# Four-bit feed-forward weights as whole numbers in one half-precision table with two product terms, the low-rank product kept apart and added in PSUM

**Profiler page.** How to read it: one execution, slowest core, us unless ns; L and a number is a source line. 1 busy time by engine, 2 the same in 40 slices (tenths; PEclk the granted TensorE clock), 3 DMA queues, 4 the chain that set the end, 5 groups by cost and what they waited for, 6 DMA issues and landing times.

```text
span 453.0 us, 11726 instructions; the slowest of 8 cores (447.2 to 453.0 us)
## 1 busy us (share of the span) xinstructions
PE 402.4 (89%) x4234; PEld 275.6 (61%) x4234; DVE 388.5 (86%) x834; ACT 321.4 (71%) x992; POOL 291.3 (64%) x282
## 2 busy tenths in 40 slices
PE   0384988599979999999999999999999999799876
PEld 0362677358845886578657865786578655655432
DVE  5879769999987998999899989998998969989461
ACT  1454659989995699569956996599658974997311
POOL 3975104756875777677767785778666756856861
PEclk9997689959998999999999999999999999999698
DMA  6986301352126322861246123622353332001201
GB/s 197 280 179 179 88 2 35 77 83 90 30 60 134 84 48 48 151 131 41 55 123 158 40 57 97 173 44 65 91 121 48 72 94 71 2 2 18 77 25 69
DMA packets 45897, 38.95 MB, mean 86 GB/s; under 512 B 29888, under 2 KB 30912, under 8 KB 45840
## 3 DMA queue, kind: packets, MB, share of 16 engines
q1 hardware_dynamic: 43872, 38.03, 34.2%
q0 software_dynamic: 416, 0.17, 0.3%
q10 hardware_dynamic: 1552, 0.01, 0.2%
HBM read 15.64 MB, written 4.19 MB: 44 GB/s over the span
## 4 chain that ended last, share of the span: by engine, by line
PE 70%; ACT 15%; DVE 7%; issue 3%; DMA 3%; POOL 0%; SPq 0%; ACTq 0%; DVEq 0%
PE wide L542 45%; PE ps_loc L588 6%; ACT prob L893 5%; PE ps_pt L573 5%; PE ps_prev L556 3%; PE ps_own L564 2%; DMA stage<-L_attn_qkv_w 2%; ACT lat_s L948 2%; ACT qk_f L921 2%; PE wide L744 1%; PE wide L668 1%; ACT prob L884 1%; DVE prob_t L1473 1%; PE wide L597 1%; DVE prob L1456 1%
## 5 line engine op out<-in xcount | busy, mean ns | idle before, releaser
L893 ACT ACTIVATE prob<-prob,ebias,scales 128x128 f32<-128x128 f32 x256 | 124.1, 486 | 2.1
L1217 POOL TENSOR_TENSOR prob<-prob,pinv 128x512 f32<-128x512 f32 x64 | 66.7, 1043 | 83.5 <-DVE pinv L1465 83.3
L542 PE MATMUL wide<-xT,wqk 128*128 128x256 f16 x768 | 92.9, 280 | 4.1 <-DVE wqk L397 4.1
L542 PEld LDWEIGHTS wide<-xT,wqk 128*128 128x128 f16 x768 | 76.6, 101 | 14.9 <-DVE wqk L397 4.1
L884 ACT ACTIVATE prob<-ps_prev 128x512 f32<-128x512 f32 x60 | 35.4, 590 | 45.1 <-PE ps_prev L559 45.1
L1149 POOL TENSOR_TENSOR qk_s<-qk_f,qk_s 128x512 f16<-128x512 f32 x32 | 38.2, 1195 | 31.3 <-DVE qk_s L1547 31.3
L1456 DVE COPY_PREDICATED prob<-own_mask,ps_own 128x512 f32<-128x512 int32 x64 | 46.8, 730 | 4.8 <-ACT prob L884 2.6
L893 ACT ACTIVATION_READ_ACCUMULATOR prob<-prob,ebias,scales 128x1 f32 x256 | 48.1, 188 | 0.0
L1472 DVE TENSOR_TENSOR prob_t<-ps_pt,prev_t 128x512 f32<-128x512 f32 x64 | 42.9, 670 | 5.4 <-PE ps_pt L573 5.3
L542 PE MATMUL wide<-wffn,yT 128*128 128x512 f16 x192 | 47.3, 400 | 0.2 <-ACT yT L911 0.2
L542 PE MATMUL wide<-wv,xT 128*128 128x512 f16 x192 | 46.2, 392 | 0.0
(11 more groups left out here) (238 smaller groups left out, 851.1 us busy)
## 6 DMA issues: line engine op xcount, KB each, us to landing
q_st<-qk_s SPq DMA_DIRECT2D x96, 64.0 KB, 2.0
k_st<-qk_s SPq DMA_DIRECT2D x96, 64.0 KB, 2.0
xin<-L_attn_x SPq DMA_DIRECT2D x8, 512.0 KB, 5.3
stage<-L_attn_x SPq DMA_DIRECT2D x8, 512.0 KB, 5.6
y<-stage SPq DMA_DIRECT2D x16, 256.0 KB, 2.1
stage<-L_attn_qkv_w SPq DMA_DIRECT2D x4, 512.0 KB, 9.5
vals<-L_attn_qkv_w SPq DMA_DIRECT2D x1, 1024.0 KB, 15.7
prob_t<-L_attn_rkv_w SPq DMA_DIRECT2D x1, 512.0 KB, 12.7
```

Source lines behind the costliest of these rows:

```text
L542: mm = pe.matmul(outp, lhs(a, k), rhs(b, k), start=(t == 0), stop=(t == len(terms) - 1))
L893: ins = act.activation(prob[:, slot(g, s), h, :], prob[:, slot(g, s), h, :], ACT.Exp, scale=s_exp, bias=ebias[:, s % 2, h:h + 1], accum_ou ...
L1217: pool.tensor_tensor(prob[:, slot(g, s)], prob[:, slot(g, s)], pinv[:, s % 2].unsqueeze(2).to_broadcast([P, HQ, P]), ALU.mult).then_inc(no ...
```

**Old kernel.**

- time, median of 3 runs: 453.54 us (453.2 to 454.3)
- the profiled execution: 454.7 us, span of its slowest core 453.0 us
- spans of the 8 cores: 447.2 to 453.0 us
- TensorE (PE) matmul busy: 402.4 us, 89%, 4234 matmuls
- VectorE (DVE) busy: 388.5 us, 86%, 834 instructions
- ScalarE (ACT) busy: 321.4 us, 71%, 992 instructions
- GpSimd (POOL) busy: 291.3 us, 64%, 282 instructions
- feed-forward matmuls, 128x512 f16 x192: 47.3 us busy
- chain that ended last: PE 70%, ACT 15%, DVE 7%

**Task.**

```python
def simulate_quantize_int4(w):
    scale = jnp.max(jnp.abs(w)) / 7.0
    q = jnp.clip(jnp.round(w / scale), -8.0, 7.0)
    return q * scale

def _L0_ffn_ref(x, kernel, bias, a, b):        # kernel 512x512, a 512x16, b 16x512
    w = simulate_quantize_int4(kernel)
    y = jnp.einsum('bsd,df->bsf', x, w) + bias
    lora = jnp.einsum('bsr,rf->bsf', jnp.einsum('bsd,dr->bsr', x, a), b)
    return y + lora

x = x + _L0_attn_ref(_layernorm(x), ...)
x = x + _L0_ffn_ref(_layernorm(x), ffn_kernel, ffn_bias, ffn_a, ffn_b)
```

**Patch.** The quantised kernel is stored as whole numbers, times a power of two, in one half-precision table `wffn`, with no low part. The feed-forward product has two terms per chunk of 128 inputs (the high and the low part of the rows, times that table) in place of three. The product of a and b is no longer made. Instead `low_rank` multiplies the turned rows of a whole group with a table of a (16 matmuls of 32 output partitions and 256 columns, in a use of its own in the PSUM ring); ScalarE writes the result to `lr_s` in half precision, VectorE replaces its upper half with the low part, and one further 128x512 matmul for each tile of rows multiplies it with a table of b in the bank of the feed-forward product. The tables of a and b are made by VectorE in the body of group 1. In the last body the output products of group 7 come ahead of the feed-forward products of group 6, and the last two products are cut in two, `ffn_whole` and `ffn_low`.

```diff
+QUP = 4096.0
+INNER = 8192.0
...
         ("qk", 3, 1), ("rep", 0, -1), ("rep", 1, -1),
-        ("v", 1, 0), ("ffn", 0, -2), ("lt", 0, 0),
+        ("lr", 0, -2), ("v", 1, 0), ("ffn", 0, -2), ("lt", 0, 0),
         ("rq", 0, 1), ("ffn", 1, -2), ("lo", 0, 0),
...
-        wffn = sb("wffn", [P, 2, KC, D], F16)
+        wffn = sb("wffn", [P, KC, D], F16)
+        lr_a = sb("lr_a", [P, KC, 8, RANK], F16)
+        lr_b = sb("lr_b", [P, D], F16)
+        lr_scale = sb("lr_scale", [P, 1], F32)
+        lr_pick = sb("lr_pick", [P, 1], F32)
+        lr_s = sb("lr_s", [P, GTOK], F16)
...
-            def turn_a():
-
-                pe.wait_ge(a_in, 16)
-                pe.wait_ge(ident_done, 1)
-                pe.transpose(ps_loc[:, 0:P], a_pad, ident[:]).then_inc(a_turned, 1)
-
-            def a_times_b(k):
-                pe.wait_ge(a_copied, 1)
-                pe.wait_ge(b_in, 16 * KC)
-                r = slice(HD * k, HD * k + HD)
-                pe.matmul(ab_banks[k][:], a_t[r], b_low[r], start=True, stop=True).then_inc(ab_mm, 1)
...
-            def ffn(g, j):
+            def y_is_turned(g, j):
+
+                if y_by_pe(g - 2):
+                    after(pe, ytr_out, y_turns(g - 2) + j + 1)
+                else:
+                    after(pe, y_turned[j], 16 * (g - 1))
+
+            def low_rank(g):
 
                 if is_group(g - 2):
                     if g == 2:
-                        for n in range(PARTS["ffn"]):
-                            pe.wait_ge(low_done["ffn", n], 1)
-                    if y_by_pe(g - 2):
-                        after(pe, ytr_out, y_turns(g - 2) + j + 1)
-                    else:
-                        after(pe, y_turned[j], 16 * (g - 1))
+                        pe.wait_ge(lr_ready, 1)
+                    for j in range(GT_TILES):
+                        y_is_turned(g, j)
+                    ring_free(pe, g, "lr")
+                    for n in range(KC // 2):
+                        for part in range(2):
+                            for half in range(2):
+                                for pair in range(2):
+                                    k, at = 2 * pair + n, HD * (2 * half + pair)
+                                    block = 4 * part + 2 * half
+                                    mm = pe.matmul(ring_bank(g, "lr")[at:at + HD, 0:GTOK],
+                                                   lr_a[:, k, block:block + 2, :].rearrange("p s r -> p (s r)"),
+                                                   yT[:, part, k, :], start=(n == 0 and part == 0),
+                                                   stop=(n == 1 and part == 1))
+                    ring_done(mm, "lr")
+
+            def ffn_whole(g, j):
+
+                if is_group(g - 2):
+                    if g == 2:
+                        pe.wait_ge(ffn_ready, 2)
+                    y_is_turned(g, j)
                     ring_free(pe, g, "ffn", j)
-                    mm = three(ring_bank(g, "ffn", j)[:], lambda s, k: yT[:, s, k, j * P:j * P + P],
-                               lambda s, k: wffn[:, s, k, :], KC)
-                    ring_done(mm, "ffn")
+                    for k in range(KC):
+                        for part in range(2):
+                            pe.matmul(ring_bank(g, "ffn", j)[:], yT[:, part, k, j * P:j * P + P], wffn[:, k, :],
+                                      start=(k == 0 and part == 0), stop=False)
+
+            def ffn_low(g, j):
+
+                if is_group(g - 2):
+                    after(pe, lr_out, g - 1)
+                    ring_done(pe.matmul(ring_bank(g, "ffn", j)[:], lr_s[:, j * P:j * P + P], lr_b[:], start=False,
+                                        stop=True), "ffn")
+
+            def ffn(g, j):
+                ffn_whole(g, j), ffn_low(g, j)
...
-                    turn_a()
-                    a_times_b(0), a_times_b(1)
-
-                    pe.wait_ge(ab_copied, 1)
-                    a_times_b(2), a_times_b(3)
                     latent_kv(g), rq(g)
...
+                    if s == 4:
+                        low_rank(g)
...
-                gate_rows(g, 1), ffn(g, 0), turn(*at(2)), attend(*at(1)), scores(*at(5)), ffn(g, 1), turn(*at(3))
+                gate_rows(g, 1), low_rank(g), ffn(g, 0), turn(*at(2)), attend(*at(1)), scores(*at(5)), ffn(g, 1), turn(*at(3))
...
-                ffn(g + 1, 0), project(g + 1, 0), turn_y(g + 1, 1), project(g + 1, 1), ffn(g + 1, 1), turn_y(g + 2, 0)
-                turn_y(g + 2, 1), ffn(g + 2, 0), ffn(g + 2, 1)
+                project(g + 1, 0), turn_y(g + 1, 1), low_rank(g + 1), project(g + 1, 1), ffn(g + 1, 0), ffn(g + 1, 1)
+                turn_y(g + 2, 0), ffn_whole(g + 2, 0), turn_y(g + 2, 1), low_rank(g + 2), ffn_whole(g + 2, 1)
+                ffn_low(g + 2, 0), ffn_low(g + 2, 1)
...
-            def copy_a():
-
-                act.wait_ge(a_turned, 1)
-                act.activation(a_t, ps_loc[:, 0:P], ACT.Copy).then_inc(a_copied, 1)
-
-            def copy_ab(k):
-
-                act.wait_ge(ab_mm, k + 1)
-                act.activation(ab[k // HALF][:, k % HALF], ab_banks[k][:], ACT.Copy).then_inc(ab_copied, 1)
+            def low_rank_high(g):
+
+                if is_group(g - 2):
+                    after(act, lr_mm, g - 1)
+                    after(act, ffn_mm, GT_TILES * (g - 2))
+                    act.activation(lr_s[:], ring_bank(g, "lr")[:, 0:GTOK], ACT.Copy, scale=lr_scale[:]).then_inc(lr_hi, 1)
...
-                         lambda: None,
+                         lambda: low_rank_high(g),
...
-                    copy_a()
-                    copy_ab(0), copy_ab(1), copy_ab(2), copy_ab(3)
...
-            def scale_ab():
-
-                act.wait_ge(up_done, 3)
-                for t in ab:
-                    act.activation(t, t, ACT.Copy, scale=int4_inv).then_inc(ab_scaled, 1)
-
-            def ffn_high(n):
-
-                act.wait_ge(w_ffn_done, n + 1)
-                high_half(act, "ffn", n)
-                act.wait_ge(high_done["ffn"], n + 1)
-                scale_in_place(act, "ffn", n)
-
-
-            prepared = {(0, 5): [lambda: out_high(0), lambda: out_high(1), scale_ab],
-                        (1, 0): [lambda: ffn_high(0), lambda: ffn_high(1)]}
+
+            prepared = {(0, 5): [lambda: out_high(0), lambda: out_high(1)]}
...
-                        (1, 0): [lambda: low_half_on_pool(pool, "ffn", 0)],
-                        (1, 1): [lambda: low_half_on_pool(pool, "ffn", 1)]}
...
-            def quantise_add():
+            def quantise_take():
                 for n, w in enumerate(w_ffn):
-                    dve.wait_ge(ab_scaled, n + 1)
-                    dve.scalar_tensor_tensor(w, w, ROUND, ab[n], ALU.subtract, ALU.add).then_inc(w_ffn_done, 1)
+                    dve.tensor_scalar(wffn[:, n * HALF:n * HALF + HALF], w, ROUND, col(up, FFN), ALU.subtract,
+                                      ALU.mult).then_inc(ffn_ready, 1)
+
+            def low_rank_weights():
+
+                dve.wait_ge(halves_done, 2)
+                link(dve.tensor_reduce(in_half, halves, AX_X, ALU.max))
+                dve.tensor_scalar(lr_scale[:], in_half, 1.0 / INNER, None, ALU.mult)
+                link(dve.tensor_scalar(lr_pick[:], in_half, -1.0, 1.0, ALU.mult, ALU.add))
+                dve.memset(lr_scale[0:P // 2], 1.0 / INNER)
+                link(dve.memset(lr_pick[0:P // 2], 0.0))
+                link(dve.tensor_scalar(lr_a[:], a_rows.unsqueeze(2).to_broadcast([P, KC, 8, RANK]), col(up, LOWA), None,
+                                       ALU.mult))
+                link(dve.scalar_tensor_tensor(lr_a[:, :, 1, :], a_rows, col(up, LOWA), lr_a[:, :, 0, :], ALU.mult,
+                                              ALU.subtract))
+                dve.memset(lr_a[:, :, 5, :], 0.0)
+                link(dve.tensor_scalar(b_rows, b_rows, b_scale, None, ALU.mult))
+                link(dve.tensor_scalar(lr_b[:], b_rows, lr_pick[:], None, ALU.mult))
+                dve.tensor_tensor(lr_b[:], b_rows, lr_b[:], ALU.subtract).then_inc(lr_ready, 1)
+
+            def low_rank_low(g):
+
+                if is_group(g - 2):
+                    upper = slice(P // 2, P)
+                    after(dve, lr_hi, g - 1)
+                    dve.scalar_tensor_tensor(lr_s[upper], ring_bank(g, "lr")[upper, 0:GTOK], 1.0 / INNER, lr_s[upper],
+                                             ALU.mult, ALU.subtract).then_inc(lr_out, 1)
...
-                        lambda: (qk_high(g, 3), values(g, 1), norm_x(g)),
+                        lambda: (low_rank_low(g), qk_high(g, 3), values(g, 1), norm_x(g)),
...
-                        (0, 7): [gate_weights, quantise_round, quantise_add]}
+                        (0, 7): [gate_weights, quantise_round], (1, 0): [quantise_take], (1, 1): [low_rank_weights]}
```

(90 more changed lines are left out.)

10 lines of the change are left out of this document (3 added, 7 removed).

**Outcome.** The kernel now needs 2.6% more time.

The changed kernel is slower: 465.77 us, median of 10 runs (463.92 to 467.33), where the kernel before took 454.38 us beside it. The ratio is 1.0259, 95% interval 1.0238 to 1.0281, so about 11.4 us were lost. The profiled execution has spans of 458.9 to 464.2 us on the 8 cores, all of them longer than the same cores before.

A forecast was written before the change was run, and what follows sets the result against it. TensorE was taken to set the pace in the middle of the kernel. Gains of 3 + 2.7 + 0.5 - 0.5 + 0.5, about 6 us, gave 447.2 us, between 441.5 and 452.0.

The forecast's parts named there:

- What the change takes from TensorE there is time saved, as long as VectorE keeps up.: Five full bodies: TensorE sets the pace, so its smaller work saves net 0.5 to 0.7 us per group, 3 us.
- VectorE gets one small instruction per group and stays below TensorE.: Middle of the kernel: VectorE, busy 46.34 us where TensorE has 50.00, gets little added work and does not set the pace.
- The strongest way to the other side: Late eviction and low part, or a ring bank, hold TensorE over 1 us per group; last body stretches: 455.5 us.
- The start, 2.7 us.: Start of the kernel: without the product of a and b TensorE goes on at 45.7 us instead of 48.4.
- The tables, 0.5 us of gain at most.: ScalarE and GpSimd lose the feed-forward table's splits, but VectorE holds that stretch and gets new instructions: at most 0.5 us.
- The last body, 0.5 us of loss and 0 to 1 us of gain.: Last body: ScalarE's added eviction costs 0.5 us; at the very end the new order gains 0 to 1 us.

**Why the prediction was wrong.**

The prediction was 447.2 us (441.5 to 452.0), faster with a chance of 0.87. The kernel took 465.77 us where the one before took 454.38 us, slower by 2.6%.

**Main cause.** The low-rank product, kept apart, made TensorE wait, which the sum had at nothing. In the five full bodies it takes a place in the ring of four PSUM banks, and so the second value product needs the bank of the fourth query/key product, which before went to the use behind it. ScalarE empties that bank late: TensorE waited 1.68 us for it in each body, 8.4 us in all. With that place in the ring alone, and no instruction of the change, the kernel before took 3.4% longer (ratio 1.0342, 1.0325 to 1.0359).

That wait is not the whole. With the low-rank product the kernel takes 465.77 us, without it 449.97 us, which is 0.8% faster than the kernel before. Of these 15.8 us its own work on TensorE is about 8: in each of 8 groups 0.55 us from the start of the narrow matmuls to the next instruction, and 0.21 for each of the two further ones. The other half is read as waits and the lower clock behind them. With ScalarE's eviction moved ahead of that wait the kernel took 461.26 us, with the last body reordered as well 460.81 us, so the two large waits are a little under half of what was lost.

**"What the change takes from TensorE there is time saved, as long as VectorE keeps up."** This step failed. TensorE's work was sized well: the narrow matmuls took 0.62 us per group against an estimate of 0.65 to 0.9, and a body's step 4 (where they stand) became 0.44 us longer and its step 6 0.65 us shorter. The step left out ScalarE's place in the order. The trace of before had the number: the value product began at 217.71 us and the activations on the bank behind it ended at 219.93 us. With the new ring the product has to wait out these 2.2 us; the narrow matmuls themselves cover about half a microsecond, and 1.68 us stay.

It left out a second limit too. The first scores of the next group wait for the transfers of the stacked keys, and these stand in their queue behind the store of the first feed-forward tile. VectorE finishes that tile about 35.7 us after the first scores of the body in the kernel before, in the changed one and in the one without the low-rank product alike, where the clock held. In the bodies of groups 3 to 5 of the kernel before the last transfer landed only 0.09 to 0.8 us (median 0.36) ahead of those scores, so in three of the five bodies about half of the 0.7 us saved would have met this limit even without the wait for the bank. Two kernels ran into it. Without the low-rank product the scores began 0.09 us after the last landing behind the bodies of groups 2 to 5 on every core. With the eviction moved ahead they did so in 23 of 24 cases behind those of groups 3 to 5, which took 46.75 to 46.97 us on the median core where the kernel before has 46.23.

The Trainium skill says, in "TensorE: Matmul & The Clock Gate", section "Step-by-step: what each phase is for", that matmuls stay in program order, only weight loads being pulled ahead. The trace agrees: no matmul ran in the 1.68 us, though the feed-forward product stood next, and the turned rows that it reads had been there for the low-rank product already.

**"VectorE gets one small instruction per group and stays below TensorE."** On average, yes (45.70 against 48.33 us of 50); in its place, no. With ScalarE's eviction put earlier, the last matmul of the first tile waited 0.48 us for that instruction in each of the five bodies, most of the 0.7 us saved there.

**The strongest way to the other side.** The case that the prediction made against itself, with a chance of 0.06 for a slower kernel, named the right mechanism, waits for a late eviction or for a ring bank and a stretched last body, and priced it at 455.5 us. It was 10 us short, as it took about 1 us per group where 1.68 us stood in the trace, and left out what follows a wait: TensorE's clock. On the slowest core it fell behind two of the five waits. Busy time and granted clock of the changed kernel in one of them:

```profile
218.40:220.10 1.70, 0.06 (x2) 0.00 (x0) 0.89 (x3) 1.70 (x7) 0.63 (x1) 1.00 0.32 78
220.10:224.40 4.30, 4.26 (x12) 1.59 (x13) 2.80 (x5) 3.80 (x13) 4.30 (x5) 0.60 0.06 16
```

TensorE stands still for 1.7 us and then gets 0.60 of its clock, that is 1.2 GHz for most of the 4.3 us. The 12 matmuls take 4.43 us instead of 2.76, 1.67 us more.

**The start, 2.7 us.** The prediction let TensorE go on with the product with wrq when VectorE's split of these weights ended, at 45.7 us and not at 48.4. The four f32 products of a and b and their evictions did leave the chain, and TensorE does go on with the split's end. The kernel before, then the changed one, slowest cores:

```profile
48.43 2.72 PE L542 MATMUL wide<-xT,wrq 128*128 128x256 f16 x12
```

```profile
47.08 2.74 PE L535 MATMUL wide<-xT,wrq 128*128 128x256 f16 x12 [0.69 <-DVE wrq L402]
```

But the split itself ended at 47.02 us, because VectorE came to it 1.3 us later: the fourth query/key product ahead ran at a lower clock (24 matmuls in 4.45 us against 2.78). The median core gained 0.4 us up to the first scores. Four further kernels with the same start (the eviction moved, the last body reordered, both, and the low-rank product left out) gained 1.1 to 1.7 us, so the term brought 0.4 to 1.7 us; that the clock makes the spread is read and not shown.

**The tables, 0.5 us of gain at most.** Bodies 0 and 1 became 1.3 us longer. (The kernel with the ring place alone, which has no such tables, lost 0.5 us there.) VectorE builds the tables of a and b from 109.76 to 112.90 us in one piece, and behind it the evictions of the latent keys and values are late, for which TensorE waits:

```profile
112.21 0.69 DVE L1441 TENSOR_TENSOR lr_b<-loc,lr_b 128x512 f16<-128x512 f32 x1
...
115.72 0.48 DVE L1566 TENSOR_SCALAR rvT<-wide,scales,rkv_bias 128x8 f32<-128x8 f32 x2
...
116.35 2.78 PE L535 MATMUL wide<-xT,wqk 128*128 128x256 f16 x24 [1.50 <-DVE rvT L1566]
```

**The last body, 0.5 us of loss and 0 to 1 us of gain.** It lost 4.3 us up to the scores of step 7 and 1.4 us behind them. The low-rank product takes a whole group, so it waits for both turned tiles, while the first feed-forward product of before needed only one. The timeline of the changed kernel:

```profile
405.84 1.00 ACT L931 ACTIVATE yT<-wide 128x1024 f16<-128x1024 f16 x1
...
406.94 1.05 PE L791 MATMUL wide<-yT,lr_a 128*32 128x256 f16 x16 [1.93 <-ACT yT L931]
407.92 3.55 PE L806 MATMUL wide<-wffn,yT 128*128 128x512 f16 x8
```

1.93 us of wait, and then 8 matmuls at half clock in 3.55 us, nearly twice their 1.89. With the low-rank product moved behind the scores of step 5 these steps took 35.0 us instead of 38.0, with 8 matmuls still at half clock. At the end the new order has lost a filler: a feed-forward product had stood between the gate rows and the output product of the last group, and now TensorE waits there. The waits of TensorE in the changed kernel from 421 us on:

```profile
PE wide L791 <- ACT yT L931: 2.3, 2, 1.2
PE wide L535 <- POOL mT L1186: 1.6, 1, 1.6
```

**What stays open.** With the eviction earlier and the last body reordered the kernel still took 460.81 us, 1.4% more than before. The traces name the waits that are left (0.48 us per body for VectorE's low part, first scores that start late, 1.3 us in bodies 0 and 1, 2.7 us at the end). None of these was taken away by itself, so their shares are read and not shown. Whether another place in the ring for the low-rank product, or earlier transfers of the keys, would make the change pay was not run. Why the clock falls behind some waits and not behind others of the same length is not settled either.

**What to carry to other kernels.**

A new use of a shared ring of buffers moves the waits behind it by one place: in a ring of four, each of the next three uses asks for the buffer that went to the use behind it. Write down, for each of them, which buffer it will now ask for and at what time the trace shows that buffer emptied; if that is later than the use begins, the difference, less the time of the new work, is a wait in every pass. Then look for the limit that stands next, here transfers that landed 0.09 to 0.8 us before they were needed. A product over a whole group also waits for the last of its tiles, so in a tail without other work it belongs behind something that can run with the first.

**What the runs showed of the hardware.**

- Behind waits of 1.6 to 2 us of TensorE, between stretches at full clock, its granted clock fell to half at times: behind 14 of 40 waits of 2.0 us in the kernel with the ring place alone, and behind 3 of 40 of 1.6 to 1.7 us in the changed kernel. In the same five bodies of the kernel before, which have no such wait, it never fell. Most falls cost about 1.7 us (12 matmuls in 4.43 us for 2.76). Other cores and bodies had the same wait and kept the full clock (1.58 us idle, then 12 matmuls in 2.76 us on core 0).
- 16 matmuls with 32 output partitions and 256 columns, in turn in four column strips, took 0.62 us, while 12 of 128 output partitions and 256 columns took 1.48 us. One narrow matmul cost 0.039 us and a full one 0.123, a factor of 3.2. The Trainium skill gives up to 4 times for a dimension of at most 32 ("TensorEngine Tiling (Array Packing)", section "Theoretical Speedup"), and the trace comes near it.
